# Mixed graph, Mamba and expert layers on eight cores: another order of steps on every engine and other counts of zero products

**Profiler page.** One profiled execution on the slowest core, in us unless ns is written; L12 is line 12 of the kernel. 1 busy time (PEld: TensorE's weight loads), 2 busy tenths in 40 slices (PEclk: granted clock), 3 DMA queues, 4 the chain that ended last, 5 costly groups with the idle time before them and its releaser, 6 DMA issues.

```text
span 534.5 us, 7742 instructions; the slowest of 8 cores (521.1 to 534.5 us)
## 1 busy us (share of the span) xinstructions
PE 448.1 (84%) x2404; PEld 322.6 (60%) x2404; DVE 393.0 (74%) x947; ACT 341.4 (64%) x644; POOL 145.9 (27%) x174
## 2 busy tenths in 40 slices
...
DMA packets 31672, 30.19 MB, mean 56 GB/s; under 512 B 6240, under 2 KB 21344, under 8 KB 31632
## 3 DMA queue, kind: packets, MB, share of 16 engines
...
## 4 chain that ended last, share of the span: by engine, by line
PE 52%; DVE 21%; issue 8%; ACT 7%; DMA 4%; SPq 3%; POOL 3%; DVEq 0%; ACTq 0%; POOLq 0%
PE bank L706 5%; PE bank L718 5%; PE bank L708 5%; PE bank L707 4%; PE bank L720 4%; PE bank L719 4%; PE bank L67 3%; PE bank L413 2%; DVE score L307 2%; PE bank L423 2%; DVE hl L638 2%; DVE m_scaled_y L617 2%; DVE xn_rows L271 2%; DVE score L301 2%; ACT score L234 2%
## 5 line engine op out<-in xcount | busy, mean ns | idle before, releaser
L554 ACT ACTIVATE m_h<-bank,m_b 128x512 f32<-128x512 f32 x144 | 98.1, 688 | 16.2 <-PE bank L708 13.4
L638 DVE TENSOR_TENSOR hl<-m_h,hh 128x512 fp32r<-128x512 f32 x128 | 93.0, 736 | 17.5 <-ACT m_h L554 15.1
L553 ACT ACTIVATE hh<-bank,m_b 128x512 fp32r<-128x512 f32 x96 | 66.5, 692 | 32.5 <-DVE hl L638 11.0
L718 PE MATMUL bank<-hh,w2h 128*128 128x512 f32 x128 | 52.5, 410 | 5.4 <-DVE hl L638 5.2
L706 PE MATMUL bank<-m_xh,w1h 128*128 128x512 f32 x128 | 53.4, 417 | 3.6 <-ACT m_h L554 2.6
L67 PE MATMUL bank<-zero_tile 128*128 128x512 bf16 x156 | 50.1, 426 | 6.9 <-DVE g_z_least L301 3.0
L708 PE MATMUL bank<-m_xh,w1l 128*128 128x512 f32 x128 | 50.9, 398 | 0.0
L720 PE MATMUL bank<-hh,w2l 128*128 128x512 f32 x128 | 50.8, 397 | 0.0
L719 PE MATMUL bank<-hl,w2h 128*128 128x512 f32 x128 | 50.6, 395 | 0.0
L707 PE MATMUL bank<-m_xl,w1h 128*128 128x512 f32 x128 | 50.3, 393 | 0.0
L216 ACT COPY probT<-bank 128x512 f32<-128x512 f32 x56 | 32.7, 587 | 26.2 <-PE bank L413 26.0
...
## 6 DMA issues: line engine op xcount, KB each, us to landing
...
```

The lines of the kernel that those rows point to most:

```text
L553: nc.scalar.activation(hh[:, n % HR, :], ps(env.h_bank[use]), ACT.Gelu, bias=w.b1[l][:, g:g + 1])
L554: nc.scalar.activation(h[:, n % HB, :], ps(env.h_bank[use]), ACT.Gelu, bias=w.b1[l][:, g:g + 1]).then_inc(drained, 1)
L638: nc.vector.tensor_tensor(hl[:, n % HR, :], h[:, n % HB, :], hh[:, n % HR, :].bitcast(F32), ALU.subtract)\
L718: nc.tensor.matmul(y, w.w2h[l][:, e, c, :], hh[:, n % HR, :], start=c == 0, stop=False)
```

**Old kernel.**

| | before |
|---|---|
| median of 3 runs | 534.49 us (532.53 to 535.19) |
| profiled execution | 536.6 us |
| span of its slowest core | 534.5 us (cores 521.1 to 534.5) |
| TensorE products busy | 448.1 us (84%) x2404 |
| VectorE busy | 393.0 us (74%) x947 |
| ScalarE busy | 341.4 us (64%) x644 |
| GpSimd busy | 145.9 us (27%) x174 |
| chain: TensorE, VectorE, issue, ScalarE, DMA | 52%, 21%, 8%, 7%, 4% |
| chain: zero products | 2.8% |

**Reference program.**

```python
def _layernorm(x, axis=-1, eps=1e-05):
    m = jnp.mean(x, axis=axis, keepdims=True)
    v = jnp.var(x, axis=axis, keepdims=True)
    return (x - m) / jnp.sqrt(v + eps)
...
        # graph attention (layers 0 to 3; layer 3 has 4 heads)
        e = jax.nn.leaky_relu(s1[:, :, None] + s2[:, None, :], negative_slope=ALPHA)
        e = jnp.where(adj > 0, e, NEG_BIG)
        attention = jax.nn.softmax(e, axis=2)
        h_prime = jnp.einsum('bmn,bno->bmo', attention, wh)
...
            # experts (layers 1 to 3; 8 experts, top 2)
            for e in range(E):
                h = jax.nn.gelu(tokens @ w1[e] + b1[e], approximate=False)
                y = h @ w2[e] + b2[e]
                out = out + combine[:, e:e + 1] * y
...
    x = x + _L0_gnn_ref(_layernorm(x, axis=-1), adj, nodemask, L0_gnn_W, L0_gnn_a)
    x = x + _L0_ffn_ref(_layernorm(x, axis=-1), L0_ffn_W_in, ...)      # Mamba block
    x = x + _L1_gnn_ref(_layernorm(x, axis=-1), adj, L1_gnn_W, L1_gnn_a)
    x = x + _L1_ffn_ref(_layernorm(x, axis=-1), L1_ffn_router_w, ...)  # experts
    x = x + _L2_gnn_ref(...); x = x + _L2_ffn_ref(...); x = x + _L3_gnn_ref(...); x = x + _L3_ffn_ref(...)
```

**Change tried.**

`FILL` and all four lists of `ORDER` have other values. The set of steps of each engine is the same, and so are the operations, the waits and the DMAs. The products that `FILL` asks for are 156 before and 224 after (the counts of "TRANS" in layer 3 hold for each of 4 heads). The beginnings of the lists:

```diff
--- before.py
+++ after.py
@@ -1676,112 +1676,109 @@
 FILL = {
-    "Z": [[6, 0], [6, 2], [12, 0], [0, 5]],
-    "XT": [[12, 1], [2, 0], [0, 0], [0, 5]],
-    "TRANS": [[[0, 4, 0, 2], [1, 5, 0, 2]], [[3, 1, 1, 2], [1, 3, 1, 3]], [[3, 1, 2, 1], [6, 1, 1, 1]], [[0, 0, 1, 0], [1, 3, 0, 0]]],
-    "experts XT": [[1, 0], [2, 0], [2, 0]],
-    "choice": [[2, 0], [4, 0], [3, 0]],
-    "state XT": [1, 3],
-    "conv": [1, 0],
-    "mix": [4, 0, 1, 2, 3, 0, 1, 0],
-    "gated": [0, 1, 2, 0, 5, 1, 1, 0],
+    "Z": [[7, 1], [8, 0], [8, 7], [1, 2]],
+    "XT": [[7, 4], [5, 0], [6, 2], [0, 6]],
+    "TRANS": [[[1, 5, 0, 3], [3, 4, 9, 4]], [[7, 0, 3, 1], [0, 4, 10, 0]], [[8, 3, 0, 0], [2, 5, 4, 1]], [[0, 1, 0, 0], [3, 2, 1, 1]]],
+    "experts XT": [[0, 0], [0, 0], [2, 0]],
+    "choice": [[10, 0], [8, 0], [0, 0]],
+    "state XT": [0, 1],
+    "conv": [3, 6],
+    "mix": [1, 0, 2, 0, 0, 0, 4, 8],
+    "gated": [4, 0, 0, 0, 2, 0, 0, 0],
 }
 
 
 ORDER = {
     "tensor": """
-        gnn set-up 0 0 0, gnn 0 0 2, gnn 0 1 2, gnn 0 0 4, gnn set-up 0 0 1, mamba set-up 0 0 1, gnn 0 0 7-8, gnn 0 1 4,
-        gnn 0 0 9-11, gnn 0 1 7-8, gnn 0 0 12, gnn 0 1 9, gnn 0 0 13, gnn 0 1 10, gnn 0 0 14, gnn 0 1 11-13, mamba xT 0 0,
-        gnn 0 1 14, mamba dt 0 0, mamba conv 0 0, mamba sums 0 0, mamba conv 0 1-2, mamba z 0 0-1, mamba inputs 0 0,
...
+        gnn set-up 0 0 0, gnn 0 0 2, gnn 0 0 4, gnn 0 0 7-8, gnn 0 1 2, gnn 0 0 9, gnn set-up 0 0 1, gnn 0 0 10, gnn 0 1 4,
+        gnn 0 0 11, gnn 0 1 7-9, gnn 0 0 12-14, gnn 0 1 10-12, mamba set-up 0 0 1, gnn 0 1 13, mamba xT 0 0, gnn 0 1 14,
+        mamba dt 0 0, mamba conv 0 0, mamba sums 0 0, mamba conv 0 1-2, mamba z 0 0-1, mamba xT 1 0, mamba inputs 0 0,
...
     "scalar": """
-        gnn 0 0 3, gnn set-up 0 0 0, weights 0 0 0, mamba set-up 0 0 1, gnn 0 0 5, gnn 0 1 3, gnn 0 0 7, gnn set-up 0 0 1,
-        gnn 0 0 8-9, gnn 0 1 5, weights 0 0 1, gnn 0 0 10, mamba set-up 0 0 3-4, gnn 0 1 7, gnn 0 0 11, gnn 0 1 8, gnn 0 0 12,
-        gnn 0 1 9, mamba set-up 0 0 5, gnn 0 0 13, gnn 0 1 10, mamba set-up 0 0 6, gnn 0 0 16, gnn 0 1 11-13, weights 0 0 2,
...
+        gnn set-up 0 0 0, gnn 0 0 3, gnn 0 0 5, gnn 0 0 7-9, gnn 0 1 3, gnn 0 0 10, gnn 0 1 5, gnn 0 1 7, gnn 0 0 11, gnn 0 1 8,
+        gnn 0 0 12, mamba set-up 0 0 1, gnn 0 0 13, mamba set-up 0 0 3, gnn 0 1 9, mamba set-up 0 0 4, gnn 0 1 10,
+        mamba set-up 0 0 5-6, gnn 0 0 16, weights 0 0 0, gnn 0 1 11-13, mamba xT 0 0, weights 0 0 1, gnn set-up 0 0 1,
+        mamba dt 0 0, gnn 0 1 16, mamba conv 0 0-1, mamba sums 0 0, mamba conv 0 2, mamba decays 0 0, mamba z 0 0-1,
...
     "vector": """
-        gnn 0 0 0, gnn 0 1 0, gnn 0 0 1, gnn 0 1 1, gnn 0 0 2, gnn 0 0 6, gnn 0 1 2, gnn 0 0 7-10, gnn 0 1 6, gnn 0 0 11,
-        gnn 0 1 7-10, gnn 0 0 15, gnn 0 1 11, gnn 0 0 16-17, mamba set-up 0 0 0, mamba stats 0 0, mamba norm 0 0,
...
+        gnn 0 0 0-2, gnn 0 1 0, gnn 0 0 6-7, gnn 0 1 1, gnn 0 0 8-10, gnn 0 1 2, gnn 0 1 6, gnn 0 0 11, gnn 0 1 7-10,
+        gnn 0 0 15-16, mamba set-up 0 0 0, gnn 0 0 17, mamba stats 0 0, gnn 0 1 11, mamba norm 0 0, mamba set-up 0 0 1,
...
     "gpsimd": """
-        mamba set-up 0 0 0, gnn set-up 0 0 0, gnn 0 0 0, mamba set-up 0 0 2, gnn 0 1 0, mamba set-up 0 0 3-5,
-        mamba set-up 0 0 7-8, mamba rstd 0 0, weights 0 0 0, mamba set-up 0 0 9-10, mamba rstd 1 0, mamba bias 0 0,
-        mamba inputs 0 0, mamba bias 1 0, mamba grow 0 1, weights 0 0 1, mamba inputs 0 1, mamba grow 0 2, mamba inputs 0 2,
...
+        gnn set-up 0 0 0, mamba set-up 0 0 0, gnn 0 0 0, gnn 0 1 0, mamba set-up 0 0 2-5, mamba set-up 0 0 7-10, mamba rstd 0 0,
+        mamba bias 0 0, weights 0 0 0, mamba rstd 1 0, weights 0 0 1, mamba inputs 0 0, mamba bias 1 0, mamba inputs 0 1,
+        mamba grow 0 1-2, mamba inputs 0 2, mamba grow 0 3, mamba rms 0 0, mamba inputs 0 3, mamba rms 0 1, mamba inputs 1 0,
...
```

More of the change, by code:

```diff
@@ L1692 @@
     "tensor": """
-        gnn set-up 0 0 0, gnn 0 0 2, gnn 0 1 2, gnn 0 0 4, gnn set-up 0 0 1, mamba set-up 0 0 1, gnn 0 0 7-8, gnn 0 1 4,
-        gnn 0 0 9-11, gnn 0 1 7-8, gnn 0 0 12, gnn 0 1 9, gnn 0 0 13, gnn 0 1 10, gnn 0 0 14, gnn 0 1 11-13, mamba xT 0 0,
-        gnn 0 1 14, mamba dt 0 0, mamba conv 0 0, mamba sums 0 0, mamba conv 0 1-2, mamba z 0 0-1, mamba inputs 0 0,
-        mamba xT 1 0, mamba dt 1 0, mamba conv 1 0, mamba carry 0 0, mamba inputs 0 1, mamba mix 0 0, mamba conv 1 1,
@@ new lines @@
+        gnn 0 0 11, gnn 0 1 7-9, gnn 0 0 12-14, gnn 0 1 10-12, mamba set-up 0 0 1, gnn 0 1 13, mamba xT 0 0, gnn 0 1 14,
+        mamba dt 0 0, mamba conv 0 0, mamba sums 0 0, mamba conv 0 1-2, mamba z 0 0-1, mamba xT 1 0, mamba inputs 0 0,
+        mamba dt 1 0, mamba conv 1 0, mamba carry 0 0, mamba inputs 0 1, mamba mix 0 0, mamba conv 1 1, mamba inputs 0 2,
+        mamba carry 0 1, mamba mix 0 1, mamba sums 1 0, mamba conv 1 2, mamba inputs 0 3, mamba project 0 0, mamba z 1 0,
+        mamba square 0 0, mamba mix 0 2, mamba project 0 1, mamba carry 0 2, mamba square 0 1, mamba z 1 1, mamba inputs 1 0,
@@ L1701 @@
+        mamba project 0 2, mamba mix 0 3, mamba square 0 2, mamba inputs 1 1, mamba carry 1 0, mamba inputs 1 2, mamba mix 1 0,
+        mamba project 0 3, mamba square 0 3, mamba carry 1 1, mamba mix 1 1, mamba project 1 0, mamba inputs 1 3,
         mamba square 1 0, mamba mix 1 2, mamba carry 1 2, mamba project 1 1, mamba square 1 1, mamba mix 1 3, mamba project 1 2,
         mamba square 1 2, gnn 1 0 2, mamba project 1 3, mamba square 1 3, gnn 1 0 4, gnn 1 0 7-8, gnn 1 1 2, gnn 1 0 9,
-        gnn 1 1 4, gnn 1 0 10, gnn 1 1 7, gnn 1 0 11, gnn 1 1 8, gnn 1 0 12, gnn 1 1 9, gnn 1 0 13, gnn 1 1 10, gnn 1 0 14,
@@ L1704 @@
[L1704 to L1718, removed]
+        gnn 1 1 4, gnn 1 0 10, gnn 1 1 7-8, gnn 1 0 11-12, gnn 1 1 9, gnn 1 0 13, gnn 1 1 10, gnn 1 0 14, gnn 1 1 11-12,
@@ new lines @@
+        moe 0 0 2, gnn 1 1 13-14, moe 0 0 3, moe 0 0 7, moe 0 0 6, moe 0 0 8, moe 0 1 2-3, moe 0 0 9-11, moe 0 1 6,
+        moe 0 0 12-14, moe 0 1 7, moe 0 0 15-16, moe 0 1 8-9, moe 0 0 18, moe 0 1 10-13, gnn 2 0 2, moe 0 1 14-15, gnn 2 0 4,
+        moe 0 1 16, gnn 2 0 7-8, moe 0 1 18, gnn 2 0 9-13, gnn 2 1 2, gnn 2 0 14, gnn 2 1 4, gnn 2 1 7-13, moe 1 0 2, gnn 2 1 14,
+        moe 1 0 7, moe 1 0 3, moe 1 0 8-10, moe 1 0 6, moe 1 0 11-25, moe 1 1 2, moe 1 0 26-30, moe 1 1 3, moe 1 0 31-36,
+        moe 1 1 6, moe 1 0 37-39, moe 1 1 7-8, moe 1 0 40-41, moe 1 1 9-10, moe 1 0 42, moe 1 1 11-12, moe 1 0 44, moe 1 1 13-17,
@@ new lines @@
+        gnn 3 0 2, moe 1 1 18, gnn 3 0 4, moe 1 1 19-22, weights 2 0 0, moe 1 1 23, weights 2 0 1, moe 1 1 24, gnn 3 0 7-8,
+        moe 1 1 25-26, weights 2 0 2, moe 1 1 27-28, gnn 3 0 9-10, moe 1 1 29-30, gnn 3 0 11, moe 1 1 31, gnn 3 0 12, moe 1 1 32,
+        gnn 3 0 13-14, moe 1 1 33-34, gnn 3 0 15, moe 1 1 35-38, gnn 3 0 16, moe 1 1 39-42, weights 2 0 3, gnn 3 0 17,
+        moe 1 1 44, gnn 3 0 18-20, weights 2 0 4-5, gnn 3 0 21, gnn 3 1 2, gnn 3 0 22, gnn 3 1 4, gnn 3 0 23-24, gnn 3 1 7-8,
@@ new lines @@
+        gnn 3 0 25-27, gnn 3 1 9, gnn 3 0 28, gnn 3 1 10, weights 2 0 6, gnn 3 1 11, gnn 3 0 30, gnn 3 1 12, gnn 3 0 31,
+        gnn 3 1 13-19, moe 2 0 3, gnn 3 1 20, moe 2 0 4, gnn 3 1 21, moe 2 0 8, weights 2 0 7, gnn 3 1 22, moe 2 0 9, gnn 3 1 23,
+        moe 2 0 10-11, moe 2 0 7, gnn 3 1 24, moe 2 0 12-13, gnn 3 1 25-27, moe 2 0 14-15, gnn 3 1 28, moe 2 0 16, gnn 3 1 30,
+        moe 2 0 17, gnn 3 1 31, moe 2 0 18-33, moe 2 1 3, moe 2 0 34-37, moe 2 1 4, moe 2 0 38-40, moe 2 1 7-9, moe 2 0 41,
@@ L1719 @@
+        moe 2 1 10, moe 2 0 42, moe 2 1 11, moe 2 0 43, moe 2 1 12-14, moe 2 0 45, moe 2 1 15-43, moe 2 1 45
     """,
     "scalar": """
-        gnn 0 0 3, gnn set-up 0 0 0, weights 0 0 0, mamba set-up 0 0 1, gnn 0 0 5, gnn 0 1 3, gnn 0 0 7, gnn set-up 0 0 1,
-        gnn 0 0 8-9, gnn 0 1 5, weights 0 0 1, gnn 0 0 10, mamba set-up 0 0 3-4, gnn 0 1 7, gnn 0 0 11, gnn 0 1 8, gnn 0 0 12,
-        gnn 0 1 9, mamba set-up 0 0 5, gnn 0 0 13, gnn 0 1 10, mamba set-up 0 0 6, gnn 0 0 16, gnn 0 1 11-13, weights 0 0 2,
@@ new lines @@
+        gnn 0 0 12, mamba set-up 0 0 1, gnn 0 0 13, mamba set-up 0 0 3, gnn 0 1 9, mamba set-up 0 0 4, gnn 0 1 10,
+        mamba set-up 0 0 5-6, gnn 0 0 16, weights 0 0 0, gnn 0 1 11-13, mamba xT 0 0, weights 0 0 1, gnn set-up 0 0 1,
+        mamba dt 0 0, gnn 0 1 16, mamba conv 0 0-1, mamba sums 0 0, mamba conv 0 2, mamba decays 0 0, mamba z 0 0-1,
+        weights 0 0 2, mamba xT 1 0, mamba exp 0 0, weights 0 0 3, mamba inputs 0 0, mamba decays 0 1, weights 0 0 4,
+        mamba dt 1 0, mamba grow 0 1, mamba exp 0 1, mamba inputs 0 1, mamba conv 1 0, mamba decays 0 2, mamba grow 0 2,
@@ new lines @@
+        mamba exp 0 2, mamba decays 0 3, mamba inputs 0 2, mamba square 0 0, weights 0 0 5, mamba conv 1 1, mamba square 0 1,
+        mamba grow 0 3, mamba conv 1 2, mamba inputs 0 3, mamba exp 0 3, mamba rms 0 0, mamba z 1 0, mamba decays 1 0,
```

(61 more changed lines are left out.)

17 lines of the change are left out of this document (11 added, 6 removed).

**Effect.** Change in run time: -3.4%.

The changed kernel takes 516.04 us (515.01 to 518.87), against 534.84 us for the kernel before in the same comparison: 0.9657 of its time, with a 95% interval of 0.9597 to 0.9716. That is faster by 3.4%, or 18.3 us. Some executions were disturbed by a lower clock on one die: ratios leave them out, the medians and ranges beside them don't, and no stage is read from the profile of the run with the old start put back.

What follows compares the result with a forecast made beforehand. The prediction took the kernel, where the change acts first, to be bound by nothing but its order. It summed 534.5 - 16 (start) + 3 (zero products) = 521.5 and named 521 us, 509 to 531 in 8 of 10 cases.

Steps and rivals of the forecast that it cites:

- three blocks that the prediction named: Early waits: ScalarE 14.73 us before an expert cast, GpSimd 18.72 us before graph 1's deviation, TensorE 16.28 us before graph 1's transposes.
- the start: Graph 0's first scores, freed from the three early waits, start some 16 us earlier, moving all later layers forward: minus 16 us.
- the 14 us: Time at which graph 0's rows are normalised and turned in the kernel before, 14 us.
- 16 us "and no more": Cap on the gain from the earlier start: Mamba's set-up still needs loads that land near 25.3 us.
- The zero products: 68 more on TensorE (224 for 156), mostly where it would wait anyway; about an eighth charged, plus 3 us.
- 0.43 us at half clock: Upper price of one zero product on TensorE, against 0.24 us at full clock; together 16 to 29 us.
- The later lists: Reordering of the later layers, taken as worth about 0, give or take 6 us.
- The way to the other side: Extra zero products before the transposes cost TensorE 22 us in full, eating the gain: 540 us; slower by over 0.5%: 0.06.

**Why the prediction was right.**

The prediction was 521 us, 509 to 531 us, faster. Measured were 516.04 us, a gain of 18.3 us for the 13.5 us forecast. The direction, the place and the main mechanism hold; the size of one term was too small, and a bound that was set to it was wrong.

**The main cause is the order of the first 40 us.** In the kernel before, steps of graph attention layer 0 stood in the engines' lists behind steps that waited for loads of later layers: on ScalarE 14.73 us for an expert's weights, on GpSimd 18.72 us for the Mamba weights. TensorE stood 16.28 us for graph 1's rows, which came late by GpSimd's wait and which it had ahead of graph 0's row product. With the lists of this stretch alone exchanged, and everything later and all counts left as they were, the kernel took 516.23 us against 531.66 us (0.9711, 0.9634 to 0.9788). With this stretch alone put back to its old order in the changed kernel nothing of the gain was left (1.0097 of the kernel before, 1.0064 to 1.013).

**Of the three blocks that the prediction named, two were tested alone, and each of them holds the whole gain.** They stand side by side and end at nearly the same time. Moving only the cast away in the kernel before gave nothing (1.0026). Putting back only the cast in the changed kernel, 0.30 us of work, took all away (1.0072 of the kernel before; 535.7 us against 531.66 us), and so did putting back only graph 1's deviation on GpSimd (0.997). The third block, TensorE's own order with graph 1's transposes ahead of graph 0's row product, was never put back alone, so what it would cost by itself is not shown. The Trainium skill says that the queues of ScalarE, VectorE and GpSimd are strict FIFO (TensorE: Matmul & The Clock Gate, "Architectural detail: the array is 16× 32×32, not 1× 128×128"). The trace agrees: with the cast back, ScalarE stood 18.70 us ahead of it although its next step's input was there.

**The term of the sum that was mis-sized is the start, put at 16 us.** It was read from TensorE's idle time before graph 1's transposes, on one core. The step that the gain hangs on is graph 0's row product behind them. These are rows of the kernel before, first that of a fourth block and then that product (columns: start, duration, engine, line, operation, in brackets the idle time before and who ended it):

```profile
11.19 0.87 DVE L261 BATCH_NORM_STATS2 g_stats<-X 128x6 f32<-128x128 f32 x4 [6.08 <-DMA X<-in_x]
...
31.71 1.92 PE L400 MATMUL bank<-xn_T,gwa 128*128 128x512 f32 x2
```

and this is the product in the changed kernel:

```profile
11.33 1.12 PE L400 MATMUL bank<-xn_T,gwa 128*128 128x512 f32 x2 [0.68 <-ACT xn_T L192]
```

It starts 20.4 us earlier on these slowest cores, and 22.5 us earlier in the median of all eight (11.9 us for 34.4). Three things were left out of the 16 us; how much each of them holds was not measured:

- A fourth block stood on VectorE: it took graph 1's statistics before it normalised graph 0, and waited 6.08 us for graph 1's load, so graph 0's rows were ready at 14.4 us (median of the cores) for 7.8 us after. The prediction took the 14 us as given.
- The Mamba loads landed at 25.3 us on the core that was shown, but GpSimd's product behind them starts at 28.0 us in the median of the eight cores. Behind that, VectorE's normalisation of graph 1 took 3.17 us beside GpSimd's further products, on every core, and 1.11 us in the changed kernel.
- TensorE came out of its wait at a lower clock. Up to the end of attention 0 the granted clock of the kernel before was at the lower of its two levels (1.2 of 2.4 GHz) for 25.6 us, much of it in the wait (median of the cores), and in the changed kernel for none. The two row products took 1.92 us for 1.12.

The first score came 25.4 us earlier, attention 0 ended 20.5 us earlier, and with the early start alone 17.5 us of its 19.6 us were left at the end.

**The prediction held the gain to 16 us "and no more", since Mamba's set-up needs loads that land near 25.3 us.** That was wrong as a bound. The loads still land when they did (GpSimd's first product on them starts at 28.3 us in the median), but attention 0 needs nothing of them, and Mamba's first transposes come at 44.5 us (65.3 us before), long after.

**The zero products were charged with 3 us.** With the old counts in the new lists the kernel took 517.56 us against 531.66 us, and with the new ones 516.04 us against 534.84 us: the 68 more products cost nothing that these times show, and may bring up to some 4 us. Their full price was about right, as TensorE is busy with zero products 15.8 us longer, 0.23 us for each; but 0.43 us at half clock doesn't follow from the row it was read from, where 426 ns is the mean length of records that overlap (50.1 us busy for 156 is 0.32 us each). In the Mamba stage the new counts cost 4.6 us, and this comes back in the first score and the attention stages.

**The later lists, put at 0 give or take 6 us, come out near 0.** With the early start alone the ratio to the kernel before is 0.9711 and with everything 0.9657, with intervals that overlap; at the end of the profiled executions everything is 2.4 us ahead. It is a sum of large parts: against the kernel before, Mamba takes 8.1 us longer (77.7 us for 69.6), attention 1 with experts 1 takes 2.3 us less, attention 2 5.7 us less, attention 3 2.9 us less and experts 3 3.5 us longer. So the lead of 20.5 us shrinks to 12.4 us and comes back to 19.9 us. Where Mamba loses is seen in the granted clock. The table has the length of the stage, from the end of attention 0 to the last update of graph 1, and the time that the clock spent at its lower level in it, by the clock records of every core's trace, as medians of the eight cores:

```
                                                stage   at the lower level
kernel before                                    69.6          8.5
kernel before, cast alone moved                  70.9         10.2
early start alone, old later lists and counts    70.7         11.9
new lists, old counts                            73.1         17.1
changed kernel, cast back                        77.2         27.3
changed kernel                                   77.7         29.0
changed kernel, graph 1's deviation back         77.4         32.4
```

The stage grows with the time at the lower level, and both go with the later lists and the counts, not with when it starts: the three kernels with old lists and counts lie together, and so do the three with both new. The new counts place 7 more zero products in this stage (37 for 30), 1.5 to 3 us of TensorE at 0.22 to 0.43 us each (the distance of their starts at either level), and with them the clock is 11.9 us longer at the lower level. Why the clock falls where it does, and whether it is all of the loss, is not shown.

**The way to the other side** charged every new zero product in full, 22 us, for 540 us. It didn't happen.
